# A causal attention of a four-part block: where the transposition of negated maxima stands in a stream of PSUM banks

### Which function is being tuned?

```python
q = _rope(proj(W_q))            # proj: x @ w, split into 16 heads of 8
k = _rope(proj(W_k))
v = proj(W_v)
scores = jnp.einsum('bhsd,bhtd->bhst', q, k) * ATTN_SCALE
causal = jnp.triu(jnp.ones((s, s), dtype=bool), k=1)
scores = jnp.where(causal, -jnp.inf, scores)
probs = jax.nn.softmax(scores, axis=-1)
out = jnp.einsum('bhst,bhtd->bhsd', probs, v)
out = out.transpose(0, 2, 1, 3).reshape(b, s, e)
return out @ W_o
```

### Which lines change?

In the stream a turn unit stood right behind the last max unit of its half. It now stands four max units later (two for the first turn; the last turn stays at the end of the stream, where no unit follows). The number of units, and how many are due at each step, are unchanged.

```diff
+DELAY = 4
 
 
 def bank_stream():
 
 
-    flow = [x for G in range(NG) for h in range(2)
-            for x in [("max", G, qt, kt) for qt in range(4 * h, 4 * h + 4) for kt in range(qt, -1, -1)] + [("turn", G, h)]]
+    flow = []
+    for G in range(NG):
+        for h in range(2):
+            flow += [("max", G, qt, kt) for qt in range(4 * h, 4 * h + 4) for kt in range(qt, -1, -1)]
+    for G in range(NG):
+        for h in range(2):
+            late = DELAY if G or h else 2
+            flow.insert(flow.index(("max", G, 4 * h + 3, 0)) + 1 + late, ("turn", G, h))
     each = len(flow) // NG
```

### Where does the old version spend its time?

How to read it: one execution, slowest core, us unless ns; L and a number is a source line. 1 busy time by engine, 2 the same in 40 slices (tenths; PEclk the granted TensorE clock), 3 DMA queues, 4 the chain that set the end, 5 groups by cost and what they waited for, 6 DMA issues and landing times. The chain is left out here.

```text
span 1658.1 us, 26399 instructions
## 1 busy us (share of the span) xinstructions
PE 1513.3 (91%) x8338; PEld 1205.7 (73%) x8338; DVE 1361.2 (82%) x2224; ACT 996.5 (60%) x1704; POOL 506.7 (31%) x478
## 2 busy tenths in 40 slices
PE   5699999969899668999999999999999999687997
PEld 4355556547688447888888888888888888575886
DVE  7867677558689728999999999999999999766886
ACT  5256555635455246777777777777777777443553
POOL 4111212122454233322333223333223330113543
PEclk9899999979899788999999999999999999888999
DMA  4500010000454282234422334322344223002522
GB/s 141 155 20 20 20 35 5 1 30 7 98 83 84 109 263 53 66 76 89 89 58 53 79 76 89 78 54 58 76 89 89 53 54 71 20 10 72 79 88 58
DMA packets 82584, 113.82 MB, mean 69 GB/s; under 512 B 6881, under 2 KB 61153, under 8 KB 82402
## 3 DMA queue, kind: packets, MB, share of 16 engines
q1 hardware_dynamic: 82530, 113.12, 28.9%
HBM read 46.86 MB, written 15.86 MB: 38 GB/s over the span
## 5 line engine op out<-in xcount | busy, mean ns | idle before, releaser
L253 ACT ACTIVATE ab_PTh<-PS 128x512 fp32r<-128x512 f32 x512 | 278.6, 596 | 212.3 <-PE PS L207 212.2
L259 DVE TENSOR_TENSOR ab_PTl<-PS,ab_PTh 128x512 fp32r<-128x512 f32 x512 | 329.4, 685 | 30.3 <-ACT ab_PTh L253 19.8
L233 DVE TENSOR_REDUCE ab_nmax<-PS 128x1 f32<-128x1024 f32 x256 | 311.1, 1215 | 30.3 <-PE PS L195 30.3
L239 ACT ACTIVATE ab_probs<-PS,ab_nmax 128x1024 f32<-128x1024 f32 x256 | 287.1, 1122 | 2.3 <-DVE ab_nmax L233 2.3
L207 PE MATMUL PS<-ident,ab_probs 128*128 128x128 f32 x2048 | 266.5, 273 | 0.1
L207 PEld LDWEIGHTS PS<-ident,ab_probs 128*128 128x128 f32 x2048 | 237.8, 141 | 27.8 <-issue 1.3
L193 PE MATMUL PS<-ab_K,ab_QS 128*128 128x512 f32 x512 | 223.5, 437 | 13.7 <-PEq L1174 12.6
L705 DVE TENSOR_REDUCE pa_NMP<-PS 128x4 f32<-128x512 f32 x288 | 176.4, 684 | 51.4 <-PE PS L585 50.6
L195 PE MATMUL PS<-ab_K,ab_QS 128*128 128x512 f32 x512 | 202.0, 395 | 0.0
L224 PE MATMUL PS<-ab_PTl,ab_V 128*128 128x512 f32 x512 | 201.8, 394 | 0.0
L224 PE MATMUL PS<-ab_PTh,ab_V 128*128 128x512 f32 x512 | 200.4, 391 | 0.8 <-ACT ab_OT L269 0.8
(11 more groups left out here) (191 smaller groups left out, 2654.6 us busy)
## 6 DMA issues: line engine op xcount, KB each, us to landing
e_cw<-cw SPq DMA_DIRECT2D x16, 1024.0 KB, 16.0
ab_K<-ab_rh SPq DMA_DIRECT2D x64, 256.0 KB, 5.1
ab_K<-ab_T SPq DMA_DIRECT2D x64, 256.0 KB, 5.1
ab_QS<-ab_rh SPq DMA_DIRECT2D x32, 256.0 KB, 2.9
ab_QS<-ab_T SPq DMA_DIRECT2D x32, 256.0 KB, 3.7
ab_VS<-v_b SPq DMA_DIRECT2D x16, 512.0 KB, 3.9
e_raw<-in_f_w SPq DMA_DIRECT2D x20, 384.0 KB, 15.7
v_b<-ab_probs SPq DMA_DIRECT2D x8, 512.0 KB, 2.7
```

The costliest lines, as they stand in the source:

```text
L233: nc.vector.tensor_reduce(nmax[:, k % 4:k % 4 + 1], src, AX.X, ALU.max, negate=True).then_inc(A.max_ready, 1)
L239: nc.scalar.activation(prob[k % 2][:, 0:w], flat(bank(k))[:, 0:w], ACT.Exp, bias=nmax[:, k % 4:k % 4 + 1], scale=1.0, **kw).then_inc(A.p_r ...
L253: nc.scalar.activation(part(k, PTh, a, b), src(m, a, b), ACT.Copy).then_inc(A.ph_ready, 1)
L259: nc.vector.tensor_tensor(part(k, PTl, a, b), src(m, a, b), part(k, PTh, a, b), ALU.subtract).then_inc(A.pl_ready, 1)
```

### How fast was the old version?

| | |
|---|---|
| median of 3 runs | 1661.32 us (1657.39 to 1661.92) |
| the profiled execution | 1660.0 us, span 1658.1 us |
| busy over the whole span | PE 1513.3, DVE 1361.2, ACT 996.5, POOL 506.7 us |
| 160 to 200 us (inside attention A) | PE 38.48, DVE 30.21, ACT 24.29, POOL 7.35 us busy; granted clock 1.00 |
| 200 to 240 us | PE 37.81, DVE 27.44, ACT 19.91, POOL 6.54 us busy; granted clock 1.00 |
| 280 to 320 us | PE 38.06, DVE 28.30, ACT 24.08, POOL 7.92 us busy; granted clock 1.00 |

### What happened to the run time?

The kernel now needs 0.77% less time.

The changed kernel took 1649.15 us (median of 6 executions, 1642.82 to 1651.67), the kernel before 1659.37 us beside it (median of 6); the ratio is 0.9923, 95% interval 0.9908 to 0.9939, that is 12.8 us off 1661.3 us. The ratio is the figure on record and not the quotient of these two medians, which differ by only 10.2 us (0.9938); single executions of the changed kernel lie up to 8.8 us apart. Compared a second time, the same two kernels took 1648.20 and 1661.69 us, 13.5 us apart, ratio 0.9926 (0.9906 to 0.9945). The changed kernel is faster, by more than forecast.

A forecast was written before the change was run, and what follows sets the result against it. TensorE was taken to bound attention A. Removing 10.3 us of waits less 2.5 us given back, about 8 us, takes 1661.3 us to 1653.5 us, 8 times in 10 between 1648.5 and 1660.

The forecast's parts named there:

- TensorE sets the pace in attention A: In attention A, TensorE is busy about 38 of every 40 us at full granted clock, VectorE about 28 to 30.
- the seven waits of up to 1.3 us are those of half 0, in step 9: Attention A: half 0's turns wait ahead of value products; four units later they fall in step 11, behind that 2.36 us round.
- no score matmul newly waits for QX: Attention A: half 1's turns move from step 2 to 5; scores needing them start in step 8, so nothing new waits.
- the slower kernel: Attention A: VectorE falls behind, bank waits return 10 us, half 1's scores are held up; about 1666 us, slower chance 0.07.
- 8.6 us of long waits and 1.7 us of short ones: Idle time ahead of attention A's transposes of NM, to be removed: 7 long waits plus short ones, 10.3 us in all.
- Given back: 2 to 3 us: Attention A: VectorE has less rest around a turn and TensorE sometimes meets a bank not free; 2 to 3 us lost.
- No later stage is touched: Behind attention A: the change was to leave every later stage as it was.

### Why was the prediction right in kind and short in size?

**The main cause.** TensorE stood still for 1.1 to 1.3 us in each of seven groups, at the turn of half 0 (the transposition of the negated maxima NM of its four query tiles), because it issues in order and the transposition waited for a small reduction that VectorE reached only then; the value products behind it had their inputs. Now the turn comes after those value products. With the wait alone put back at its old places, everything else as changed, the kernel took 1660.96 us, ratio 1.0006 to before; with the old order and only the value products issued ahead of the turn it took 1652.02 us beside 1660.21 us, ratio 0.9952, which is 8.0 of the 12.8 us. The wait is the cause, and independent work in front of it is the cure. The other 4.8 us are not parted by timed runs. The profiles show that the changed kernel also cuts the waits of the first group, 3.4 us before, and gains 0.1 us more per group; by both, attention A ends at 335.7 and 334.2 us in it and at 336.9 us with the value products alone moved. What is left lies within the scatter of the later stages, 1308.8 to 1315.7 us over the profiles.

**That TensorE sets the pace in attention A, so that its idle time is the gain: right.** Taking off the 1.24 us shortened a group from 33.97 to 32.38 us, and to 32.49 us where the order of units stayed.

**That the seven waits of up to 1.3 us are those of half 0, in step 9, and go because the turn lands behind the value products: right.** With the turns of half 0 alone moved a group took 32.31 us, with those of half 1 alone 34.00 us. With one unit of delay instead of four, which is just enough to pass the value products, it took 32.53 us. It is the round passed that counts, not the number of units.

**That no score matmul newly waits for QX (the queries with the maxima added): right for all groups but the first.** No wait for QX is listed from 80 to 330 us; one of 0.2 us stands in group 0. With it falls what the slower kernel was to come from, scores held up by the later turns of half 1.

**"8.6 us of long waits and 1.7 us of short ones", 10.3 us removed: mis-sized, in two ways.** First, the count. The stretch that the sum was taken from began at 75 us, and the first turn, at 59.8 us with a wait of 1.70 us, was left out; and the "short ones" were no short ones but a single wait of 1.71 us, that of the turn at 77.2 us in group 0. The turns of half 1 in the later groups never waited, since a round of value products stood in front of them already. From 40 to 350 us the wait for NM was 12.0 us before and 0.5 us after. This miss hardly moved the sum, as group 0 gained only 1.9 us for both of its waits (3.4 us). Second, the price of a stop. The idle column says 1.24 us, but the stretch of TensorE's work around the turn took 4.71 us with the stop and 3.26 us where only the value products had been put in front of it, 1.45 us less; a whole group took 33.97 and 32.49 us, 1.48 us less. The changed kernel gains 1.59 us per group; the last 0.1 us goes with the new order of units, for with the wait put back that order gave 33.85 us. The Trainium skill (Perfetto Trace Analysis, Tensor Engine Instruction) says that the end of a matmul in the profile is an estimate by its size and not observed; so idle time counted from such an end need not be all that a stop costs. The trace agrees in so far as 0.07 us of the stop lie under the written end of the score pair ahead of it, whose follower starts after 0.56 us when nothing stops it and whose end is written at 0.63 us. The other 0.14 us lie behind the wait, between the starts of the transposes and of what follows them (0.55 us against 0.41), where no end is read; what they come from, no run here shows.

**"Given back: 2 to 3 us": wrong for the seven groups that the sum was made for.** The sum took 2.5 us for it, and they gave back nothing that can be seen. It supposed that VectorE needs TensorE's stops to keep up and that bank waits would come in their place. The idle time before max matmuls was 1.0 us and is 0.9 us, and before those that begin with the mask 0.6 and 0.9 us. VectorE was busy about 28 to 30 of 40 us in the groups, and each round of value products gives it 2.4 us without a new bank. Even with VectorE standing idle for 1.81 us at each turn of half 0, in the kernel that only issues the value products earlier, a group took 32.49 us. Only in group 0, where VectorE was busy for 8.00 of the 8 us from 66 to 74 us both before and after, did part of the removed idle time not come back as a gain.

**The ledger** of the second profile of the changed kernel, in which the granted clock reads 1.00 from 58 to 334 us: attention A ends 13.4 us earlier than before. At the first round of value products (85.55 us before, 82.04 us after) 3.5 us were gained: 0.3 because the keys had arrived earlier (the first mask matmul at 51.72 and 51.40 us), 1.9 in group 0 (up to the score pair ahead of the turn of group 1, at 83.22 and 81.03 us), and 1.3 at that turn, whose wait was 1.14 us. Up to the same round near the end (332.00 and 318.64 us) another 9.85 us were gained, 1.64 in each of six groups; behind that nothing. Group 0 gives less than its waits (3.4 us of idle time for NM became 1.0 us of waits for VectorE); that VectorE has no rest there fits this, but no run tests it. Against the forecast of 7.8 us the 13.4 us are 5.6 more: 2.6 are the seven stops (1.3 and 9.85 us gained, 8.6 counted), 2.5 what was not given back, 0.2 group 0 (1.9 gained, 1.7 counted) and 0.3 the earlier keys. So the step that failed is the sizing, in two terms of about equal weight: the price of a stop, and the loss to VectorE, which in these groups was nothing.

**"No later stage is touched": right, though their times scatter.** The rest of the span took 1310.5 us before, 1314.1 and 1310.0 us in two profiles of the changed kernel, and 1308.8 to 1315.7 us over all the kernels tried, which are alike there. That scatter is as large as most of the range over which single executions of the changed kernel ran, 1642.8 to 1652.7 us. By the ratio the forecast of 1653.5 us was short by 5 us of a gain of 12.8, and 0.9923 of 1661.3 us is 1648.5 us, on the low edge of the range.

### What carries over to other kernels?

On an engine that issues in order, a wait holds up all the ready work that stands behind it: look for the wait that ends just before a long piece of independent work, and change their order. It takes as much delay as brings that work in front (here one unit), and more brings little. When you size such a change, take the idle time from the whole stage, its first group too, price a stop from start to start against a place without one where the trace has it (here 1.45 us for 1.24), and subtract something for a new bottleneck only where the other engine is really without rest (here in the first group alone).

### What did the runs show of the hardware?

A wait of 1.7 us was in some profiles followed by a fall of the granted clock, and then cost more than itself. In group 0 two such waits stood before the change. With the turns of half 0 alone moved, the second was left: the clock read 1.00 from 74 to 75 us, 0.98 from 75 to 76 us, in which TensorE did nothing, and 0.50 from 76 to 82 us, while TensorE was busy without a break from 77 us on; from 83 us it was 1.00 again. In the kernel with the wait put back, the clock read 0.57 from 58 to 66 us and 0.83 from 74 to 82 us; with the turns of half 1 alone moved, 0.79 in the first of these stretches, where the wait was left; with those of half 0 alone, 0.62 in the second. In both profiles of the changed kernel, which has neither wait, it was 1.00 in both. But the kernel before and the one with the value products moved have both waits and read 1.00 as well. So of eight such waits four were followed by a fall, and what decides it no run here shows. The Trainium skill (TensorE: Matmul & The Clock Gate, "What's actually happening") says that the clock has two levels, 1.2 and 2.4 GHz, by how busy the engine has been lately; the readings between 0.50 and 1.00 would then be mixtures of the two within a stretch. The trace agrees: read by the microsecond, 0.62 from 74 to 82 us comes apart into 1.00 at first and 0.50, the lower of the two levels, from 76 to 82 us. Nor is a fall tied to these waits: the last value products of attention A took 3.92 us in one profile of the changed kernel and 2.36 us in the other, with no wait for NM near, at a clock of 0.79 and 1.00 from 326 to 334 us. How much of the measured gain comes from fewer such falls in group 0 was not measured: no timed comparison isolates it.
